# Attention layer with residual and layer norm on one Trainium2 core: variance plus eps and the negative mean made by VectorE instead of GpSimd

## The chip, the core and the metric

The program runs on 1 core of a Trainium2 chip. The metric is the device time of one execution in microseconds (us), as the median of several runs; before the change it is 438.73 us (three runs, 438.71 to 438.87). The profile is of one further execution.

Engine names are those of the profile: PE is TensorE's matmuls (PEld its weight loads), DVE VectorE, ACT ScalarE, POOL GpSimd, SP SyncE. ACTq and SPq are the queues on which ACT and SP issue instructions such as DMAs. L589 is line 589 of the kernel before.

## What is computed

Two graph attention layers over 2048 rows of 256 numbers, then a residual and a layer norm (cut to what matters):

```python
def _gat_layer(x, W, adj):
    Wh, Ws = jnp.split(x @ W, 2, axis=-1)
    a = jax.nn.softmax(Wh @ Ws.T, axis=-1) * adj
    return jax.nn.leaky_relu(a @ Wh + x, 0.01)

y = x
for l in range(2):
    y = _gat_layer(y, W_stack[l], adj)
z = x + y
out = (z - mean(z)) / sqrt(var(z) + 1e-05)      # over the 256 numbers of a row
```

The change touches only the last line.

## The kernel before

**Tiles.** The 2048 rows are 16 tiles of 128 (T = 16), one row to a partition. For a tile s, `score` on PE makes the 128x2048 scores in four banks of 512 in PSUM, with every operand split into a rounded part and a rest (hi and lo), three matmuls a product. `weigh` multiplies the transposed probabilities of a tile with the values. PE does score(s), then weigh(s-2), in both layers.

**What happens to tile s.** DVE takes the maximum of each bank (`maximum`, L570) and negates it (`negate_max`, L575). ACT makes the exponentials (`exponentials`, L434). DVE multiplies each of the four chunks with the adjacency (`mask`, L589; called masks 0 to 3 here), in place, both inputs in SBUF. After each mask three quadrants are moved by DMAs on SP's queue (`move_quadrants`, L209) and the fourth on ACT's queue (`move_last_quadrants`, L447), so that DVE's 32x32 transposes (`transpose_probs`, L606) complete the transposition two steps later. ACT rounds each transposed chunk (`round_probsT`, L414) and POOL makes its rest (`split_probsT`, L276; called splits 0 to 3), for which PE waits in `weigh` (L922).

**Three steps after its scores** a tile is finished: ACT scales the low part (`scale_pv_lo`, L403), POOL adds x (`add_x`, L281), DVE adds the high part (`add_values`, L620) and makes the leaky relu (`leaky_relu`, L632). In the second layer POOL adds the first x (`add_resid`, L286), DVE gathers the statistics (`statistics`, L638) and aggregates them into mean and variance, `mean_var` (`aggregate`, L646, one 128x2 result). From these POOL makes four results of 128x1, each with both inputs in SBUF: the negative mean (`negative_mean`, L301), variance plus eps (L291) and its power -0.5, `inv_std` (L296), both in `inverse_std`, and their product, `shift` (`shift_of_mean`, L307). ACT normalises with `inv_std` and `shift` a step later (`normalise`, L420), and SP stores the tile (`store_out`, L215).

**What sets the order.** Nothing is scheduled by a planner: each engine has its stream written out by hand, and semaphores order the streams against each other. One step of each engine in the second layer, for tile s, is:

- POOL (`step`, L310): the rest of the next tile's queries (`split_y`, L271, which waits for ACT's `yT_hi`, L395); `add_x(s-3)`; splits 0 and 1 of s-2; `add_resid(s-3)`; splits 2 and 3; then `negative_mean`, `inverse_std` and `shift_of_mean` of s-3.
- DVE (`step`, L670): four transposes of s-2, `invert_sum` (L594, L597); maximum 0, `add_values(s-3)`, maximum 1, `leaky_relu(s-3)`, maxima 2 and 3, the negated maximum; `statistics(s-3)`; mask 0, `aggregate(s-3)`, masks 1, 2, 3. Ahead of mask 0 it waits for the statistics' own semaphore and for `shift` of an earlier tile, whose `mean_var` is written over.
- ACT (`step`, L451): `round_y(s+1)`; `scale_pv_lo(s-3)`; `normalise(s-4)`; four roundings of s-2; four exponentials of s; then, mask by mask, the issue of the last quadrants.

Tiles 4 to 13 are loops over pairs of tiles (on DVE, in the second layer, 6 to 13), the others are written out. The tiles 13, 14 and 15 of the second layer are normalised by DVE at the end (L652), with `mean_var` and `inv_std` and no shift; tile 15's transposes are done by PE (`transpose_last`), its rests by DVE (`rest_of_last`, L614), and its last values by `last_tile` (L659).

Of the kernel before, what the change touches and what calls it, by code (L numbers as in the profile page):

```python
# [7 lines left out]
ALU = mybir.AluOpType  # L8
# [3 lines left out]
P = 128  # L12
# [3 lines left out]
EPS = 1e-05  # L16


def gat_resnorm_kernel(nc: bass.Bass, x: bass.AP, adj: bass.AP, W: bass.AP, out: bass.AP):
# [27 lines left out]
    with ExitStack() as ctx:  # L47
# [40 lines left out]
        neg_mean = sb("neg_mean", [P, 2])  # L88
        shift = sb("shift", [P, 2])
        minus_half = sb("minus_half", [P, 1])  # L90
        minus_one = sb("minus_one", [P, 1])
        eps = sb("eps", [P, 1])
        normed = sb("normed", [P, 2, D])

        w_loaded = [sem(f"w_loaded{l}") for l in range(L)]
# [155 lines left out]
        def _(pool):  # L251
# [2 lines left out]
            nc.gpsimd.affine_select(out=ident[:], in_=ident[:], compare_op=ALU.not_equal, fill=1.0,  # L254
                                    base=0, pattern=[[-1, P]], channel_multiplier=1).then_inc(consts_ready, 1)
            nc.gpsimd.memset(minus_half[:], -0.5).then_inc(consts_ready, 1)
            nc.gpsimd.memset(minus_one[:], -1.0).then_inc(consts_ready, 1)
            nc.gpsimd.memset(eps[:], EPS).then_inc(consts_ready, 1)
            pool.wait_ge(consts_ready, 5)

            def split_wa(l):
                pool.wait_ge(w_loaded[l], 16)
# [24 lines left out]
                                        ALU.add).then_inc(resid_ready, 1)  # L287

            def inverse_std(t, b):
                pool.wait_ge(mean_var_ready, t + 1)  # L290
                nc.gpsimd.tensor_tensor(var_eps[:, b:b + 1], mean_var[:, b, 1:2], eps[:],  # L291
                                        ALU.add).then_inc(var_eps_ready, 1)
                pool.wait_ge(var_eps_ready, t + 1)
                if not (isinstance(t, int) and t < 2):
                    pool.wait_ge(normed_ready, t - 1)
                nc.gpsimd.tensor_tensor(inv_std[:, b:b + 1], var_eps[:, b:b + 1], minus_half[:],  # L296
                                        ALU.pow).then_inc(inv_std_ready, 1)

            def negative_mean(t, b):
                pool.wait_ge(mean_var_ready, t + 1)  # L300
                nc.gpsimd.tensor_tensor(neg_mean[:, b:b + 1], mean_var[:, b, 0:1], minus_one[:],  # L301
                                        ALU.mult).then_inc(neg_mean_ready, 1)

            def shift_of_mean(t, b):
                pool.wait_ge(neg_mean_ready, t + 1)
# [4 lines left out]
            def step(l, s, b, split_next=True, values=True, finishing=True):  # L310

                if split_next:
                    split_y(l, s + 1, 1 - b)
                if finishing:
                    add_x(l, s - 3, 1 - b)
                if values:
                    split_probsT(l, s - 2, 0)
                    split_probsT(l, s - 2, 1)
                if finishing and l == L - 1:
                    add_resid(s - 3, 1 - b)  # L320
                if values:
                    split_probsT(l, s - 2, 2)
                    split_probsT(l, s - 2, 3)
                if finishing and l == L - 1:
                    negative_mean(s - 3, 1 - b)
                    inverse_std(s - 3, 1 - b)
                    shift_of_mean(s - 3, 1 - b)

# [207 lines left out]
        def _(dve):  # L536
# [41 lines left out]
            def mask(l, s, b, finishing=False):  # L578
                g = l * T + s
                dve.wait_ge(adj_loaded[b], 8 * (g - b) + 16)  # L580
                for c in range(C):
                    chunk = probs[:, c * BANK:(c + 1) * BANK].rearrange("p (m r) -> p m r", r=2 * BLK)
                    allowed = adj_sb[:, b, :].rearrange("p (m c r) -> p c m r", c=C, r=2 * BLK)[:, c, :, :]
                    if natural(l, s):
                        allowed = adj_sb[:, b, c * BANK:(c + 1) * BANK].rearrange("p (m r) -> p m r", r=2 * BLK)
                    dve.wait_ge(probs_ready, C * g + c + 1)
                    if c == 0 and l == L - 1 and finishing:
                        await_statistics(s)
                    nc.vector.tensor_tensor(chunk, chunk, allowed, ALU.mult).then_inc(masked, 1)  # L589
                    if c == 0 and l == L - 1 and finishing:  # L590
                        aggregate(1 - b)

            def invert_sum(l, t, b):
                nc.vector.tensor_reduce(row_sum[:, b:b + 1], bank_sum[:, b, :], AX_X,  # L594
# [44 lines left out]

            def await_statistics(s):  # L640
                dve.wait_ge(stats_ready, s - 2)
                if not (isinstance(s, int) and s < 5):
                    dve.wait_ge(shift_ready, s - 4)

            def aggregate(b):
                nc.vector.bn_aggr(mean_var[:, b, :], stats[:, b, :]).then_inc(mean_var_ready, 1)  # L646

            def normalise(t, b):
                if not (isinstance(t, int) and t < 2):
# [20 lines left out]
            def step(l, s, b, values=True, finishing=True, scoring=True):  # L670
                last = l == L - 1
                first = isinstance(s, int)
                if values:
                    transpose_probs(l, s - 2, b)
                    invert_sum(l, s - 2, b)
                if scoring:
                    maximum(l, s, b, 0)
                if finishing:
                    add_values(l, s - 3, 1 - b)
                if scoring:  # L680
                    maximum(l, s, b, 1)
                if finishing:
                    leaky_relu(l, s - 3, 1 - b)
                if scoring:
                    for c in range(2, C):
                        maximum(l, s, b, c)
                    negate_max(l, s, b)
                    if first and s == 2:
                        wh_rest(l, U - 1)
                if last and finishing:  # L690
                    statistics(s - 3, 1 - b)
                    if not scoring:
                        await_statistics(s)
                        aggregate(1 - b)
                if scoring:
                    mask(l, s, b, finishing)

# [20 lines left out]
            for l in range(L):  # L718
                last = l == L - 1
                wh_rest(l, 3)  # L720
                step(l, 0, 0, values=False, finishing=False)
                wh_rest(l, 4)
                wh_rest(l, 5)
                step(l, 1, 1, values=False, finishing=False)
                wh_rest(l, 6)
                if l == 0:
                    m_rest(1)
                step(l, 2, 0, finishing=False)
                step(l, 3, 1)
                if last:  # L730
                    step(l, 4, 0)
                    step(l, 5, 1)
                with dve.Fori(3 if last else 2, T // 2 - 1) as u:
                    for b in range(2):
                        step(l, 2 * u + b, b)
                step(l, T - 2, 0)
                if last:
                    step(l, T - 1, 1)
                    step(l, T, 0, scoring=False)
                    invert_sum(l, T - 1, 1)  # L740
                    for j in range(C):
                        rest_of_last(j)
                    add_values(l, T - 2, 0)
                    leaky_relu(l, T - 2, 0)
                    statistics(T - 2, 0)
                    dve.wait_ge(normed_ready, T - 3)
                    normalise(T - 3, 1)
                    await_statistics(T + 1)
                    aggregate(0)
                    last_tile()  # L750
                    statistics(T - 1, 1)
                    dve.wait_ge(stats_ready, T)
                    aggregate(1)
                    normalise(T - 2, 0)
                    normalise(T - 1, 1)
                else:
                    transpose_probs(l, T - 3, 1)
                    invert_sum(l, T - 3, 1)
                    add_values(l, T - 4, 0)
                    maximum(l, T - 1, 1, 0)  # L760
                    leaky_relu(l, T - 4, 0)
                    for c in range(1, C):
                        maximum(l, T - 1, 1, c)
                    negate_max(l, T - 1, 1)
                    keys_rest(l + 1, 0)
                    keys_rest(l + 1, 1)
                    mask(l, T - 1, 1)
                    step(l, T, 0, scoring=False)
                    for u in range(2, 6):
                        keys_rest(l + 1, u)  # L770
                    step(l, T + 1, 1, scoring=False)
                    store_y(l + 1, 0)
                    store_y(l + 1, 1)
                    keys_rest(l + 1, 6)
                    add_values(l, T - 1, 1)
                    leaky_relu(l, T - 1, 1)
                    store_y(l + 1, 2)
                    wh_rest(l + 1, 0)
                    wh_rest(l + 1, 1)
                    keys_rest(l + 1, 7)  # L780
                    wh_rest(l + 1, 2)
                    store_y(l + 1, 3)
# [237 lines left out]
```

## Time and profile before

| what | value |
|---|---|
| median of 3 runs | 438.73 us (438.71 to 438.87) |
| the profiled execution | 437.71 us |
| its span, first to last instruction | 435.8 us |
| granted TensorE clock over the span | 0.999 |
| POOL L276, the splits | 124 instructions, 168.4 us busy, mean 1385 ns |
| DVE L589, the masks | 128 instructions, 109.9 us busy, mean 905 ns |
| HBM read, written | 36.70 MB, 2.10 MB |

Busy time is time in which an engine has an instruction under way, waiting for a port included; a span of the profile is a little shorter than the time of the execution, which has what lies before the first and after the last instruction too. A row such as `[0.94 <-ACT yT_hi L395]` says that the engine was idle for 0.94 us ahead of the instruction and that ACT's write of `yT_hi` ended that.

### The profile page before, as it was taken

The page shows a single profiled execution, that of the slowest core. Times are in us where ns is not written, and L with a number is a line of the kernel's source. Part 1 is how long each engine was busy: PE and PEld are TensorE (multiplying, and loading weights), DVE is VectorE, ACT ScalarE, POOL GpSimd, SP SyncE. Part 2 cuts the span into 40 slices and gives each one's busy share as a digit, 9 for nine tenths or more (in the row PEclk, how much of TensorE's full clock was granted, in tenths as well). Part 3 has the DMA queues.
Part 4 walks back from the last instruction along what each step waited for, and adds up shares of the span by engine and source line. Part 5 has one row for each costly group of instructions (what it writes and reads, how often), then busy time and mean ns, then how long its engine had stood idle before and what let it go on. Part 6 is the DMA issues. An engine that isn't in the chain of part 4 may idle for free.

```text
span 435.8 us, 8059 instructions
## 1 busy us (share of the span) xinstructions
PE 423.8 (97%) x2234; PEld 358.7 (82%) x2234; DVE 346.6 (80%) x626; ACT 213.7 (49%) x507; POOL 258.9 (59%) x273
## 2 busy tenths in 40 slices
PE   8999999999999999999999999999999999999994
PEld 7888888888888888888888878787888888888774
DVE  3635799989898888898544678999999999999965
ACT  4523465555454545545423355545555555555550
POOL 2110166656565656664641025888889989888882
PEclk9999999999999999999999999999999999999999
DMA  8402767676666666766400276657666666676401
GB/s 287 195 0 60 208 188 205 182 199 186 199 186 199 184 200 184 202 182 193 134 0 2 66 211 185 196 178 211 198 203 192 203 193 202 194 202 190 121 12 38
DMA packets 33399, 71.62 MB, mean 164 GB/s; under 512 B 8800, under 2 KB 12896, under 8 KB 29280
## 3 DMA queue, kind: packets, MB, share of 16 engines
q1 hardware_dynamic: 27424, 63.20, 48.4%
q10 hardware_dynamic: 5952, 8.13, 7.4%
q8 instruction: 11, 0.18, 0.2%
q14 instruction: 12, 0.10, 0.1%
HBM read 36.70 MB, written 2.10 MB: 89 GB/s over the span
## 4 chain that ended last, share of the span: by engine, by line
PE 52%; DVE 17%; POOL 12%; issue 8%; ACTq 4%; ACT 3%; DMA 1%; DVEq 1%; POOLq 1%; SPq 0%
PE pv L912 13%; DVE probs L589 10%; POOL probsT_lo L276 7%; PE scores L881 7%; PE scores L882 7%; PE scores L880 7%; PE pv L922 7%; ACTq L447 3%; POOL resid L286 2%; PE scores L858 2%; POOL pv_lo L281 2%; DVE bank_max L570 2%; PE scores L860 2%; PE scores L859 2%; DVE probsT L606 1%
## 5 line engine op out<-in xcount | busy, mean ns | idle before, releaser
L276 POOL TENSOR_TENSOR probsT_lo<-probsT,probsT_hi 128x512 fp32r<-128x512 f32 x124 | 168.4, 1385 | 3.9 <-ACT probsT_hi L414 3.9
L912 PE MATMUL pv<-wh,probsT_hi 128*128 128x512 f32 x496 | 135.0, 394 | 0.4 <-ACT probsT_hi L414 0.3
L589 DVE TENSOR_TENSOR probs<-probs,adj_sb 128x512 f32<-128x512 f32 x128 | 109.9, 905 | 19.4 <-ACT probs L434 17.2
L434 ACT ACTIVATE probs<-scores,neg_max 128x512 f32<-128x512 f32 x128 | 86.4, 688 | 75.6 <-DVE neg_max L575 75.2
L271 POOL TENSOR_TENSOR yT_lo<-yT,yT_hi 128x256 fp32r<-128x256 f32 x32 | 23.7, 741 | 131.9 <-ACT yT_hi L395 131.9
L880 PE MATMUL scores<-keys_hi,yT_hi 128*128 128x512 f32 x256 | 100.3, 392 | 1.0 <-ACT probs L434 1.0
L881 PE MATMUL scores<-keys_lo,yT_hi 128*128 128x512 f32 x256 | 100.0, 391 | 0.0
L882 PE MATMUL scores<-keys_hi,yT_lo 128*128 128x512 f32 x256 | 99.9, 390 | 0.0
L912 PEld LDWEIGHTS pv<-wh,probsT_hi 128*128 128x128 f32 x496 | 86.6, 189 | 13.7 <-issue 0.8
L922 PEld LDWEIGHTS pv<-wh,probsT_lo 128*128 128x128 f32 x512 | 76.3, 188 | 18.8 <-POOL probsT_lo L276 9.6
L570 DVE TENSOR_REDUCE bank_max<-scores 128x1 f32<-128x512 f32 x128 | 84.9, 683 | 7.6 <-PE scores L882 7.2
L922 PE MATMUL pv<-wh,probsT_lo 128*128 128x256 f32 x512 | 83.7, 285 | 1.8 <-POOL probsT_lo L276 0.8
L606 DVE STREAM_TRANSPOSE probsT<-moved 128x512 f32<-128x512 f32 x124 | 76.9, 674 | 0.0
L414 ACT CAST probsT_hi<-probsT 128x512 fp32r<-128x512 f32 x124 | 68.1, 618 | 6.3 <-DVE probsT L606 6.3
L880 PEld LDWEIGHTS scores<-keys_hi,yT_hi 128*128 128x128 f32 x256 | 48.1, 188 | 10.5 <-issue 1.2
L882 PEld LDWEIGHTS scores<-keys_hi,yT_lo 128*128 128x128 f32 x256 | 48.1, 188 | 10.3
L881 PEld LDWEIGHTS scores<-keys_lo,yT_hi 128*128 128x128 f32 x256 | 48.0, 188 | 9.1
L395 ACT CAST yT_hi<-yT 128x256 fp32r (+1 forms) x32 | 13.1, 409 | 72.2 <-PE scores L882 45.7
L281 POOL TENSOR_TENSOR pv_lo<-pv_lo,x_all 128x256 f32<-128x256 f32 x31 | 23.0, 741 | 18.5 <-ACT pv_lo L403 18.5
L434 ACT ACTIVATION_READ_ACCUMULATOR probs<-scores,neg_max 128x1 f32 x128 | 25.9, 203 | 0.0
L550 DVE TENSOR_TENSOR keys_lo<-tp,keys_hi 128x512 fp32r<-128x512 f32 x16 | 10.5, 686 | 16.9 <-ACT keys_hi L370 16.9
L557 DVE TENSOR_TENSOR wh<-pv,wh 128x512 fp32r<-128x512 f32 x16 | 10.9, 689 | 13.5 <-ACT wh L375 13.5
(85 smaller groups left out, 376.8 us busy)
## 6 DMA issues: line engine op xcount, KB each, us to landing
adj_sb<-in_adj_dram SPq DMA_DIRECT2D x32, 1024.0 KB, 5.2
moved<-probs SPq DMA_DIRECT2D x372, 64.0 KB, 2.0
moved<-probs ACTq DMA_DIRECT2D x124, 64.0 KB, 2.3
out_dram<-normed SPq DMA_DIRECT2D x16, 128.0 KB, 4.9
moved<-in_L_gnn_W_stack_dram SPq DMA_DIRECT2D x2, 512.0 KB, 6.3
x_all<-in_x_dram SPq DMA_DIRECT2D x2, 512.0 KB, 5.9
x_all<-in_x_dram SPq DMA_DIRECT2D x1, 768.0 KB, 8.1
x_all<-in_x_dram SPq DMA_DIRECT2D x1, 256.0 KB, 2.9
```

The lines of the kernel that those rows point to most:

```text
L276: nc.gpsimd.tensor_tensor(probsT_lo[:, j, :], probsT[:, j, :], probsT_hi[:, j, :].bitcast(F32), ALU.subtract).then_inc(probsT_split, 1)
L281: nc.gpsimd.tensor_tensor(pv_lo[:, b, :], pv_lo[:, b, :], x_all[:, l, t, :], ALU.add).then_inc(pv_rest_ready, 1)
L414: nc.scalar.copy(probsT_hi[:, j, :], probsT[:, j, :]).then_inc(probsT_hi_ready, 1)
L434: nc.scalar.activation(probs[:, c * BANK:(c + 1) * BANK], scores[:, c, :], ACT.Exp, bias=neg_max[:, b:b + 1], accum_out=bank_sum[:, b, c:c ...
L570: nc.vector.tensor_reduce(bank_max[:, b, c:c + 1], scores[:, c, :], AX_X, ALU.max).then_inc(bank_max_ready, 1)
L589: nc.vector.tensor_tensor(chunk, chunk, allowed, ALU.mult).then_inc(masked, 1)
L606: nc.vector.transpose(probsT[:, j, :].rearrange("p (i a q) -> p a i q", i=JB, a=A), moved[:, b, :, (j // 2) * D:(j // 2 + 1) * D].rearrang ...
L880: nc.tensor.matmul(dst, yT_hi[:, b, k, :], hi, start=(k == 0), stop=False)
L881: nc.tensor.matmul(dst, yT_hi[:, b, k, :], lo, start=False, stop=False)
L882: mm = nc.tensor.matmul(dst, yT_lo[:, b, k, :], hi, start=False, stop=(k == K - 1))
L912: nc.tensor.matmul(pv[:, b, :], hi, wh[:, m, :], start=first and i == 0, stop=False)
L922: mm = nc.tensor.matmul(pv[:, b, 0:D], lo, wh[:, m, 0:D], start=False, stop=final and i == JB - 1)
```

## The change

The two constant tiles `minus_one` and `eps`, their memsets, POOL's addition of eps and POOL's negative mean are taken out. DVE gets both as operations with an immediate scalar: variance plus eps behind mask 1, the negative mean behind mask 2, and variance plus eps alone behind `aggregate` at the three places where no mask follows. POOL keeps the power and the product. The wait on `shift` moves from the front of mask 0 to the negative mean.

```diff
@@ POOL
-            nc.gpsimd.memset(minus_one[:], -1.0).then_inc(consts_ready, 1)
-            nc.gpsimd.memset(eps[:], EPS).then_inc(consts_ready, 1)
-            pool.wait_ge(consts_ready, 5)
+            pool.wait_ge(consts_ready, 3)
@@ POOL, inverse_std
-                pool.wait_ge(mean_var_ready, t + 1)
-                nc.gpsimd.tensor_tensor(var_eps[:, b:b + 1], mean_var[:, b, 1:2], eps[:],
-                                        ALU.add).then_inc(var_eps_ready, 1)
                 pool.wait_ge(var_eps_ready, t + 1)
...
-            def negative_mean(t, b):
-                pool.wait_ge(mean_var_ready, t + 1)
-                nc.gpsimd.tensor_tensor(neg_mean[:, b:b + 1], mean_var[:, b, 0:1], minus_one[:],
-                                        ALU.mult).then_inc(neg_mean_ready, 1)
@@ POOL, step
-                    negative_mean(s - 3, 1 - b)
                     inverse_std(s - 3, 1 - b)
                     shift_of_mean(s - 3, 1 - b)
@@ DVE, mask
                     nc.vector.tensor_tensor(chunk, chunk, allowed, ALU.mult).then_inc(masked, 1)
-                    if c == 0 and l == L - 1 and finishing:
-                        aggregate(1 - b)
+                    if l == L - 1 and finishing:
+                        if c == 0:
+                            aggregate(1 - b)
+                        elif c == 1:
+                            variance_plus_eps(s - 3, 1 - b)
+                        elif c == 2:
+                            negative_mean(s - 3, 1 - b)
@@ DVE
             def await_statistics(s):
                 dve.wait_ge(stats_ready, s - 2)
-                if not (isinstance(s, int) and s < 5):
-                    dve.wait_ge(shift_ready, s - 4)
...
+            def variance_plus_eps(t, b):
+                dve.wait_ge(mean_var_ready, t + 1)
+                if not (isinstance(t, int) and t < 2):
+                    dve.wait_ge(inv_std_ready, t - 1)
+                nc.vector.tensor_scalar(var_eps[:, b:b + 1], mean_var[:, b, 1:2], EPS, None,
+                                        ALU.add).then_inc(var_eps_ready, 1)
+
+            def negative_mean(t, b):
+                dve.wait_ge(mean_var_ready, t + 1)
+                if not (isinstance(t, int) and t < 2):
+                    dve.wait_ge(shift_ready, t - 1)
+                nc.vector.tensor_scalar(neg_mean[:, b:b + 1], mean_var[:, b, 0:1], -1.0, None,
+                                        ALU.mult).then_inc(neg_mean_ready, 1)
@@ DVE, step without scores (tile 13)
                         aggregate(1 - b)
+                        variance_plus_eps(s - 3, 1 - b)
@@ DVE, the end
                     aggregate(0)
+                    variance_plus_eps(T - 2, 0)
                     last_tile()
                     statistics(T - 1, 1)
                     dve.wait_ge(stats_ready, T)
                     aggregate(1)
+                    variance_plus_eps(T - 1, 1)
                     normalise(T - 2, 0)
                     normalise(T - 1, 1)
```

## Rows read from the trace of the kernel before

**Rows 1.** The page: busy times by engine, and the chain that ended last.
```profile
PE 423.8 (97%) x2234; PEld 358.7 (82%) x2234; DVE 346.6 (80%) x626; ACT 213.7 (49%) x507; POOL 258.9 (59%) x273
...
PE 52%; DVE 17%; POOL 12%; issue 8%; ACTq 4%; ACT 3%; DMA 1%; DVEq 1%; POOLq 1%; SPq 0%
```

**Rows 2.** Who waited for whom: us in total, times, longest us.
```profile
PEld pv L922 <- POOL probsT_lo L276: 9.6, 23, 0.7
...
DVE pv_sum L659 <- PE pv L922: 0.8, 1, 0.8
```

**Rows 3.** The chain that ended last, first and second layer: start, us, what.
```profile
110.10 0.91 PE pv L912 x4
...
121.17 0.91 PE pv L912 x4
...
321.04 1.15 DVE probs L589
...
332.41 1.15 DVE probs L589
```

**Rows 4.** Timeline, tile s=6: DVE's masks one by one, ACT's last quadrant. Columns: start us, us, what.
```profile
309.83 1.13 DVE L589 TENSOR_TENSOR probs<-probs,adj_sb 128x512 f32<-128x512 f32 x1 [0.20 <-ACT probs L434]
310.88 0.17 DVE L646 BATCH_NORM_AGGREGATE mean_var<-stats 128x2 f32<-128x6 f32 x1
310.98 1.68 DVE L589 TENSOR_TENSOR probs<-probs,adj_sb 128x512 f32<-128x512 f32 x1
312.58 0.68 DVE L589 TENSOR_TENSOR probs<-probs,adj_sb 128x512 f32<-128x512 f32 x1
313.19 0.68 DVE L589 TENSOR_TENSOR probs<-probs,adj_sb 128x512 f32<-128x512 f32 x1
314.11 0.58 ACTq L447 DMA_DIRECT2D moved<-probs  x1
```

**Rows 5.** Timeline of the same stretch, POOL.
```profile
309.12 1.29 POOL L276 TENSOR_TENSOR probsT_lo<-probsT,probsT_hi 128x512 fp32r<-128x512 f32 x1
310.37 1.74 POOL L276 TENSOR_TENSOR probsT_lo<-probsT,probsT_hi 128x512 fp32r<-128x512 f32 x1
312.06 0.64 POOL L301 TENSOR_TENSOR neg_mean<-mean_var,minus_one 128x1 f32<-128x1 f32 x1
312.67 0.65 POOL L291 TENSOR_TENSOR var_eps<-mean_var,eps 128x1 f32<-128x1 f32 x1
313.47 0.80 POOL L296 TENSOR_TENSOR inv_std<-var_eps,minus_half 128x1 f32<-128x1 f32 x1 [0.16 <-POOL var_eps L291]
...
315.55 0.75 POOL L271 TENSOR_TENSOR yT_lo<-yT,yT_hi 128x256 fp32r<-128x256 f32 x1 [0.94 <-ACT yT_hi L395]
```

**Rows 6.** Timeline behind the last masks, tile 13: DVE and POOL, then PE.
```profile
423.88 0.18 DVE L646 BATCH_NORM_AGGREGATE mean_var<-stats 128x2 f32<-128x6 f32 x1
...
424.14 0.19 POOL L291 TENSOR_TENSOR var_eps<-mean_var,eps 128x1 f32<-128x1 f32 x1 [0.76 <-DVE mean_var L646]
...
424.41 0.55 POOL L296 TENSOR_TENSOR inv_std<-var_eps,minus_half 128x1 f32<-128x1 f32 x1
...
424.94 0.39 PE L922 MATMUL pv<-wh,probsT_lo 128*128 128x256 f32 x1 [0.51 <-DVE probsT_lo L614]
```

**Rows 7.** Timeline, DVE, second layer's tile 0: four masks, no POOL work.
```profile
244.55 2.63 DVE L589 TENSOR_TENSOR probs<-probs,adj_sb 128x512 f32<-128x512 f32 x4 [0.92 <-ACT probs L434]
```

**Rows 8.** Timeline, tile s=7: mask 3 and ACT's issue of the last quadrant.
```profile
324.41 0.68 DVE L589 TENSOR_TENSOR probs<-probs,adj_sb 128x512 f32<-128x512 f32 x1
325.17 0.55 ACTq L447 DMA_DIRECT2D moved<-probs  x1
```

**Rows 9.** The same two, tile s=14.
```profile
403.39 0.68 DVE L589 TENSOR_TENSOR probs<-probs,adj_sb 128x512 f32<-128x512 f32 x1
404.82 0.78 ACTq L447 DMA_DIRECT2D moved<-probs  x1
```

**Rows 10.** Timeline, POOL's last additions of eps.
```profile
432.20 0.28 POOL L291 TENSOR_TENSOR var_eps<-mean_var,eps 128x1 f32<-128x1 f32 x1 [2.09 <-DVE mean_var L646]
```

More of the change, by code:

```diff
@@ L90, in gat_resnorm_kernel @@
         minus_half = sb("minus_half", [P, 1])
-        minus_one = sb("minus_one", [P, 1])
-        eps = sb("eps", [P, 1])
         normed = sb("normed", [P, 2, D])
```

## The prediction

> **What bounds the kernel now.** I read the page first [rows 1]: PE is busy 97% of the span, DVE 80%, POOL 59%, and yet the chain that ended last is only 52% PE, with 17% DVE and 12% POOL. The reader should ask where PE lets another engine set the pace. The releases [rows 2] answer: PE's weight load of L922 sat idle for POOL's split L276 23 times, 9.6 us in all. The chain of work that ended last [rows 3] shows why: over each tile of the second layer it goes round one ring, masks, ACT's issue of the last quadrant, cast `yT_hi`, POOL's `yT_lo`, `pv_lo`, two splits and `resid`, DVE's `stats`, masks again. From one mask 0 to the next it is 11.21 us (309.83 to 321.04) and then 11.37 us (to 332.41); the first layer's starts of weigh are 11.07 us apart (110.10 to 121.17). PE is within 2% of its own pace, but in the second layer this ring is the longer of the two, so a delay in it is not absorbed by PE.
>
> What runs inside it is best seen in tile s=6 [rows 4, 5]. POOL's split 2 is 309.12 to 310.41; DVE's mask 0, issued at 309.83, ends at 310.96; POOL's split 3 starts at 310.37 and ends at 312.11 (1.74 instead of 1.29 us); mask 1, issued at 310.98, ends at 312.66. The two engines take turns: mask 0 ends 0.55 us after split 2, mask 1 0.55 us after split 3, split 3 1.15 us after mask 0. These masks and all these POOL instructions read two tensors in SBUF. Then `neg_mean`, issued at 312.06, ends at 312.70, 0.05 us behind mask 1; `var_eps` ends at 313.32, 0.05 behind mask 2; `inv_std` (the power), issued at 313.47 during mask 3, ends at 314.27, 0.40 behind it. Alone they take 0.19 and 0.55 [rows 6]: each has about 0.14 us of front and then needs the other engine gone. Masks 1, 2, 3 end 0.60 and 0.61 us apart, where four masks with no POOL work near take 2.63 [rows 7], 0.65 apart in the mean. So the two small POOL operations cost the masks nothing now, and what stands behind mask 3, the transposes, has one input and does not wait for POOL.
>
> **What is taken from POOL.** In a masking step 0.64 (`neg_mean`) and 0.65 us (`var_eps`) [rows 5], in s=3 to 15, 13 times. I cost this at nothing. Its cover is POOL's own idle time: before `yT_lo` at 315.55 it has waited 0.94 us for ACT's `yT_hi` [rows 5]. Without that idle time POOL would set the ring, and the 1.3 us would be a gain in every tile. PE's last split is ahead of all of it. The two memsets at the start lie under the first loads.
>
> **What is put on DVE.** Two 128x1 operations between masks 1 and 2 and masks 2 and 3. No row has a 128x1 tensor_scalar. The nearest is `mean_var` between masks 0 and 1: mask 1 starts 0.10 us after it (310.88, 310.98 [rows 4]); I take 0.09 each. Lower end 0, if one fits in the 0.60 between masks; upper end 0.17, the duration of `mean_var`. Their waits, on `mean_var`, `inv_std` and `shift` of earlier tiles, were met long before; DVE's sequencer meets them under mask 1's 1.68 us, and what is queued behind them, masks 2 and 3 and then the transposes, could not have run. The wait on `shift` that leaves mask 0 has no worth: mask 0 has to let split 2 finish, 0.58 us after its issue.
>
> **Where the power goes.** Now it starts after mask 3 is under way. After the change it waits only for DVE's `var_eps`. With mask 1 ending at 312.66, `var_eps` starts at 312.58, mask 2 at 312.68 and ends at 313.36. POOL hears of `var_eps` 0.08 us after its end (`mean_var` ends at 424.06, L291 starts at 424.14 [rows 6]), so the power is issued near 312.85, loses to mask 2 and stands first in line when that ends. It then needs 0.40 us, to 313.76. `neg_mean` runs meanwhile; mask 3 comes behind. If the power keeps the port to its end, mask 3 ends 0.55 later, at 314.31 instead of 313.87: 0.44 us late, and I carry 0.45. If it keeps it only while it reads, mask 3 is late by the two small operations, 0.18. No row shows a two-input DVE operation issued during a power that has the port, so these are the two bounds. I take the first: both splits of [rows 5] hold a mask out to their very end, since a mask still needs 0.55 us after either, and a power is a POOL instruction with two inputs like them.
>
> On what the rows leave open there is a rule: by the Trainium skill, "SBUF — State Buffer", section "Who interferes with whom", whichever of a GpSimd operation and a DVE operation with two SBUF inputs comes first has the shared pair for the whole instruction, and the other blocks fully. By it the sum would be the 4.7 us below, by a port freed after the read 1.7; the mask-and-split turns agree with the rule, and no row here shows it for a power.
>
> **The sum.** In odd tiles (s=7 [rows 8]) ACT issues the last quadrant 0.08 us after mask 3 (325.09, 325.17), so the whole 0.45 enters the ring. In even tiles (s=6 [rows 4]) that issue stands at 314.11, behind the one before, 0.24 us after mask 3; 0.15 or so is swallowed and 0.30 enters. At s=14 the queue is 0.75 behind (mask 3 ends 404.07, issue 404.82 [rows 9]): nothing. Masks at s=3, 5, 7, 9, 11, 13 and 15: 7 x 0.45 = 3.2. At s=4, 6, 8, 10, 12: 5 x 0.30 = 1.5. At s=15 there is no quadrant to issue, but the transposes, then the casts and splits, are the chain. Together +4.7.
>
> **The tail** [rows 6, 10] has the other two placements. For tile 13 `var_eps` stands ahead of `row_sum`, the reciprocal and L614, for which PE waits 0.51 at 424.94: +0.2. For tile 15 DVE's own sum at 432.16, in place of POOL's at 432.20 of 0.28 us, lets the last power start 0.2 earlier: -0.2. For tile 14 DVE afterwards waits 0.8 us for PE's last matmul anyway [rows 2]. Net 0. The profiled execution took 437.71 us (span 435.8 and 1.9 around it), so its like would be 442.4; the median of the three runs is 438.73, 1.0 above it, and I forecast 443.4 against that median.
>
> **Rivals.** (a) *The power frees the port after reading*: the odd tiles pay 0.18, the even ones 0.09 (mask 2's 0.09 moves the issue queue): 7 x 0.18 + 5 x 0.09 = 1.7, so 440.4. For it: a POOL operation of 128x1 outlasts the mask by only 0.05, so reads are short and the power's other 0.36 is computing. Against: no sign that any POOL instruction lets go early. (b) *The additions are hidden*: 128x1 operations slip between masks at no spacing and the power reads within a gap; nothing moves, 438.7. Against: `mean_var` cost mask 1 its 0.10, though under a split. (c) *Not slower but faster*: the port is what the small POOL operations cost. Each has it for 0.05 us at the ends of masks 1 and 2; if masks 2 and 3 then start that much sooner, and the power fits in the same way, 12 x 0.1 = 1.2 us comes back and with 0.2 of the tail the time is 437.3. The place is masks 2 and 3 in every tile; it decides when they end less than 0.60 apart with the DVE additions between them. Against: 0.60 is no longer than without POOL. (d) *A worse power*: DVE's `neg_mean` itself waits for the port behind it, so mask 3 starts another 0.09 late; 12 x 0.09 on top gives 444.5. A rule would have it so: by the Trainium skill, "SBUF — State Buffer", the same section, tensor_scalar can enter a mode with both ports and then contends too; no row here shows it at one element.
>
> **How the numbers follow.** The power holding the port, (d) with it: 0.52. (a): 0.23. (b): 0.12. (c): 0.13. The likeliest case by itself runs from 442.0 (0.05 per addition, more swallowed by the ACT queue) to 445.2 ((d) and dearer additions, at 0.17 each 12 x 0.16 = 1.9 over the 4.7 at most). The range for 8 in 10 takes in (a) with additions down to 0.05 each (+0.5 to +1) and leaves out (c) and most of (b): 439.2 to 445.2. A measurement of this kernel tells about 0.2% (0.9 us) from no change. Cases over +0.9 us: the first, and (a) but for its small end: 0.74; within: (b) and the small end of (a), 0.13; faster: (c), 0.13.
>
> **What would show it.** In the changed profile: `inv_std` issued during mask 2, ending some 0.4 after it; mask 3 lasting about 1 us instead of 0.68, and ending 0.55 after the power; masks 2 and 3 of a tile ending near 0.96 apart; mask 0 to mask 0 near 11.65 instead of 11.21 and 11.37; PE's wait for split 3 longer by as much; POOL idle over 1.5 us ahead of `yT_lo`. A mask 3 of 0.68 us right behind `neg_mean` with the power overlapping it shows (a). If the ring's period stays at 11.3 though mask 3 is late, my claim that ACT's issue passes it on is wrong; if masks close up under 0.60, (c). If the issue queue of ACT or the order of split 3 and mask 0 flips, the sum by tiles fails though its terms hold.

## The result and the profile after

Against the kernel before, measured beside it, the change takes 1.0026 times as long, 95% interval 1.0017 to 1.0035: medians of 440.14 and 438.99 us, 20 runs each. It is slower by about 1.15 us (0.75 to 1.5), where 4.7 was forecast. The direction holds and the size does not. That 440.14 lies inside the stated range is owed to the room that was left in it for rival (a), not to the case that was taken, which by itself began at 442.0. The profiled execution took 439.37 us, its span is 437.4.

First the page of the changed kernel, to be read beside [rows 1].

```profile
PE 424.8 (97%) x2234; PEld 359.2 (82%) x2234; DVE 350.1 (80%) x655; ACT 213.5 (49%) x507; POOL 242.8 (56%) x242
```

POOL gave up 16 us of busy time and DVE took on 29 instructions; PE's busy share is what it was. What the change did lies in the masks. The timeline of tile s=6, DVE one instruction at a time (start us, us), beside [rows 4]:

```profile
310.54 1.21 DVE L576 TENSOR_TENSOR probs<-probs,adj_sb 128x512 f32<-128x512 f32 x1
311.76 1.69 DVE L576 TENSOR_TENSOR probs<-probs,adj_sb 128x512 f32<-128x512 f32 x1
313.37 0.14 DVE L642 TENSOR_SCALAR var_eps<-mean_var 128x1 f32<-128x1 f32 x1
313.43 0.68 DVE L576 TENSOR_TENSOR probs<-probs,adj_sb 128x512 f32<-128x512 f32 x1
314.03 0.14 DVE L649 TENSOR_SCALAR neg_mean<-mean_var 128x1 f32<-128x1 f32 x1
314.09 0.68 DVE L576 TENSOR_TENSOR probs<-probs,adj_sb 128x512 f32<-128x512 f32 x1
...
314.91 0.57 ACTq L434 DMA_DIRECT2D moved<-probs  x1
```

And POOL in the same stretch, beside [rows 5]:

```profile
309.90 1.29 POOL L272 TENSOR_TENSOR probsT_lo<-probsT,probsT_hi 128x512 fp32r<-128x512 f32 x1
311.15 1.74 POOL L272 TENSOR_TENSOR probsT_lo<-probsT,probsT_hi 128x512 fp32r<-128x512 f32 x1
313.67 0.85 POOL L289 TENSOR_TENSOR inv_std<-var_eps,minus_half 128x1 f32<-128x1 f32 x1 [0.77 <-DVE var_eps L642]
314.66 0.19 POOL L295 TENSOR_TENSOR shift<-neg_mean,inv_std 128x1 f32<-128x1 f32 x1
316.35 0.74 POOL L267 TENSOR_TENSOR yT_lo<-yT,yT_hi 128x256 fp32r<-128x256 f32 x1 [1.49 <-ACT yT_hi L382]
```

The reader is to see three things. The turns of masks 0 and 1 with splits 2 and 3 are as before. The power is issued while mask 2 runs (313.67) and ends at 314.52, 0.41 behind the end of mask 2 at 314.11. And mask 3 does not wait for it: it starts at 314.09, lasts 0.68 us as mask 2 did, and ends at 314.77, although the power is under way until 314.52. What is new between the masks is only DVE's own: 0.06 us from each small operation's start to the mask behind it. Masks 1, 2 and 3 end 0.66 us apart, where it was 0.60 and 0.61.

The ring, in the chain that ended last (start us, us, what), beside [rows 3]:

```profile
310.54 0.61 DVE probs L576
...
321.80 0.58 DVE probs L576
...
333.17 0.61 DVE probs L576
```

Two tiles take 22.63 us from mask 0 to mask 0, where it was 22.58 (309.83 to 332.41). Mask 3 is 0.12 us later behind mask 1 in every tile from s=3 on, and half of that or less reaches the period: from one mask 1's end to the next, the mean over s=6 to 13 is 0.06 us longer out of even tiles (11.20 and 11.26) and 0.03 out of odd ones (11.37 and 11.39). In ACT's queue nearly all of it is lost. In s=6 the last quadrant's issue now starts 0.14 us behind mask 3 (314.77, 314.91) instead of 0.24. Tile s=7, mask 3 and that issue, beside [rows 8]:

```profile
325.35 0.67 DVE L576 TENSOR_TENSOR probs<-probs,adj_sb 128x512 f32<-128x512 f32 x1
...
326.06 0.51 ACTq L434 DMA_DIRECT2D moved<-probs  x1
```

It starts 0.03 behind the mask (326.03, 326.06) and lasts 0.51, where it was 0.08 behind and 0.55: there too the issue queue had been slower than the masks: the last two issues of this tile started 0.64 us apart before (324.53, 325.17), the masks ended 0.60 apart.

What reaches the period out of an even tile comes mostly by another way, DVE's own stream. Behind the masks come the transposes, two maxima and the leaky relu, and this last one, with both inputs in SBUF, takes turns with POOL's split 1. The leaky relu and split 1 in the step of s=9, before and then after:

```profile
340.63 0.47 DVE L632 SCALAR_TENSOR_TENSOR resid<-pv_sum 128x256 f32<-128x256 f32 x1
340.76 1.49 POOL L276 TENSOR_TENSOR probsT_lo<-probsT,probsT_hi 128x512 fp32r<-128x512 f32 x1
```

```profile
341.59 0.41 DVE L624 SCALAR_TENSOR_TENSOR resid<-pv_sum 128x256 f32<-128x256 f32 x1
341.62 1.52 POOL L272 TENSOR_TENSOR probsT_lo<-probsT,probsT_hi 128x512 fp32r<-128x512 f32 x1
```

Split 1 ends 1.15 and 1.14 us behind the leaky relu (341.10 and 342.25, 342.00 and 343.14), as split 3 does behind mask 0. The later DVE runs against POOL, the longer split 1 lasts, and all of POOL's ring behind it is later. This is so in the steps of odd tiles, which belong to the periods out of even ones. There the leaky relu was issued 0.13 us ahead of split 1 and is now 0.03 ahead. Once it comes second, it has to wait for the whole split (experiments 3 and 8).

The tail, beside [rows 6] and [rows 10]. Behind the last masks, tile 13:

```profile
425.27 0.18 DVE L636 BATCH_NORM_AGGREGATE mean_var<-stats 128x2 f32<-128x6 f32 x1
...
425.48 0.15 DVE L642 TENSOR_SCALAR var_eps<-mean_var 128x1 f32<-128x1 f32 x1
...
425.55 0.15 DVE L586 TENSOR_REDUCE row_sum<-bank_sum 128x1 f32<-128x4 f32 x1
...
426.54 0.74 PE L929 MATMUL pv<-wh,probsT_lo 128*128 128x256 f32 x4 [0.71 <-DVE probsT_lo L606]
```

At the end, tile 15:

```profile
433.53 0.18 DVE L636 BATCH_NORM_AGGREGATE mean_var<-stats 128x2 f32<-128x6 f32 x1
433.75 0.15 DVE L642 TENSOR_SCALAR var_eps<-mean_var 128x1 f32<-128x1 f32 x1
433.83 0.41 DVE L656 TENSOR_SCALAR normed<-resid,mean_var,inv_std 128x256 f32<-128x256 f32 x1
433.98 0.67 POOL L289 TENSOR_TENSOR inv_std<-var_eps,minus_half 128x1 f32<-128x1 f32 x1 [2.35 <-DVE var_eps L642]
...
434.75 0.41 DVE L656 TENSOR_SCALAR normed<-resid,mean_var,inv_std 128x256 f32<-128x256 f32 x1 [0.51 <-POOL inv_std L289]
```

PE waits 0.71 us for DVE's first rest instead of 0.51: the +0.2 of the tail is there. Of the -0.2 only 0.06 came: from the last aggregate's start to the last normalise it is now 1.22 us (433.53 to 434.75), and was 1.28 (431.94 to 433.22, both starts in the trace before). The power needs 0.67 instead of 0.55. It ends at 434.65, 0.41 behind DVE's normalising of tile 14, as it ends 0.41 behind a mask: by that likeness the normalising, a tensor_scalar of 256 elements, had kept it out.

### The profile page after: what moved, and what is told of

The parts are those of the page before. It is cut to its first block, busy times and chain, and to the rows that moved or that the text cites. A ratio compares the mean times of both kernels' runs of the same rounds, so it can differ in the third digit from the quotient of the medians.

```text
span 437.4 us, 8069 instructions
## 1 busy us (share of the span) xinstructions
PE 424.8 (97%) x2234; PEld 359.2 (82%) x2234; DVE 350.1 (80%) x655; ACT 213.5 (49%) x507; POOL 242.8 (56%) x242
## 4 chain that ended last, share of the span: by engine, by line
PE 53%; DVE 18%; issue 11%; POOL 9%; ACT 3%; ACTq 2%; DVEq 1%; POOLq 1%
PE pv L919 13%; DVE probs L576 7%; PE scores L888 7%; PE scores L889 7%; PE pv L929 7%; PE scores L887 7%; POOL probsT_lo L272 5%; DVE bank_max L557 3%; DVE probsT L598 3%; ACTq L434 2%; POOL resid L282 2%; PE scores L865 2%; PE scores L867 2%; PE scores L866 2%; POOL pv_lo L277 2%
## 5 line engine op out<-in xcount | busy, mean ns | idle before, releaser
L576 DVE TENSOR_TENSOR probs<-probs,adj_sb 128x512 f32<-128x512 f32 x128 | 114.3, 927 | 19.1 <-ACT probs L421 17.3
L289 POOL TENSOR_TENSOR inv_std<-var_eps,minus_half 128x1 f32<-128x1 f32 x16 | 13.4, 840 | 15.2 <-DVE var_eps L642 15.2
```

## The experiments

**Theory A**, formed on the profile after: a power is short for the port; each DVE addition moves the masks behind it by 0.06 us; ACT's queue swallows most of that; the tail has 0.15 us of its own. **Rivals**: B, the tail is all of the cost; C, what is taken from POOL matters; D, DVE instructions cost wherever they stand; H, a POOL instruction does keep the port, and one element is too short to show it; E, something beyond A's terms.

Theory A knew one way for the lateness, through ACT's queue; the one through the leaky relu stands in the same rows and is taken up below where it decides something.

The "pair" below is the mean time that two tiles take, from the end of a mask 1 to the one two tiles on, s=6 to 13, from each profile's own DVE rows: 22.56 us before, 22.64 after.

**1. One addition instead of two.**

```diff
+                        elif c == 1:
+                            variance_plus_eps(s - 3, 1 - b)
-                        elif c == 2:
-                            negative_mean(s - 3, 1 - b)
@@ POOL, step
+                    negative_mean(s - 3, 1 - b)
                     inverse_std(s - 3, 1 - b)
```

(POOL has its constant -1 again, and the wait on `shift` stands ahead of mask 0 as before.)

> DVE makes variance plus eps (behind mask 1 and in the tail); POOL keeps the negative mean, at its old place. Theory A (each DVE addition makes the masks behind it 0.06 us later, the ring takes the part that ACT's issue queue does not swallow, and the tail has 0.15 us of its own): masks 2 and 3 end 0.66 and 0.60 after the one before, mask 3 is 0.06 later, nearly all swallowed; +0.3 to +0.7 us against the kernel before. Rival B (only the tail costs): +0.15 with the loop unchanged, and the same as the full change otherwise. Rival C (POOL instructions behind the power's place matter): mask spacing longer than 0.66 somewhere.

Measured 1.0007 (0.9993 to 1.0021), +0.3 us. Masks end 0.66 and 0.60 apart and a pair takes 22.59 us. It agrees with A in spacing and time, and is too small to reject the others by its time.

**2. The loop without the tail.**

```diff
@@ POOL, the end (the same for T - 2 and T - 1)
+                    add_eps(T - 3, 1)
                     inverse_std(T - 3, 1)
@@ DVE
-                        variance_plus_eps(s - 3, 1 - b)
-                    variance_plus_eps(T - 2, 0)
-                    variance_plus_eps(T - 1, 1)
```

> The change in the mask loop alone; in the tail (tiles 13, 14, 15) POOL adds eps as in the kernel before. Theory A: mask spacing as in the full change, and the time between the last aggregate of tile 13 and the first L614 back to the 0.34 us of before; +0.7 to +1.0 us against the kernel before. Rival B (only the tail costs): 0 within 0.3 us.

Measured 1.0013 (1.0001 to 1.0026), +0.6 us (0.04 to 1.1), a little under A's +0.7 to +1.0. The stretch from aggregate to L614 is back at 0.34 us. B expected 0 within 0.3 us, and the interval does not exclude that. The rows do: a pair takes 22.65 us with the tail as before, so the loop has a cost of its own.

**3. Eight additions instead of two.**

```diff
                             variance_plus_eps(s - 3, 1 - b)
+                            for i in range(3):
+                                nc.vector.tensor_scalar(spare[:, i:i + 1], mean_var[:, 1 - b, 1:2], EPS, None,
+                                                        ALU.add).then_inc(spared, 1)
```

(and the same three behind the negative mean)

> The change, with three more 128x1 tensor_scalar behind each of the two, into spare columns: eight DVE additions per masking step instead of two. Theory A: each takes 0.06 us between the masks, so mask 3 ends about 0.48 us later than before; ACT's queue swallows 0.1 to 0.2 of that in each tile, so 12 x 0.3 to 0.38 = +3.6 to +4.6 us in all against the kernel before. Rival B (the tail): +1.2 as the change. A spacing above 0.06 each would say that an addition is dearer when it stands behind another.

Measured 1.0136 (1.0118 to 1.0153), +6.0 us. This run shows that DVE's lateness behind mask 1 is what costs. Its timeline in tile s=7, DVE and then POOL, from the step's leaky relu on:

```profile
319.06 1.47 DVE L634 SCALAR_TENSOR_TENSOR resid<-pv_sum 128x256 f32<-128x256 f32 x1
...
322.90 1.58 DVE L578 TENSOR_TENSOR probs<-probs,adj_sb 128x512 f32<-128x512 f32 x1 [0.62 <-ACT probs L423]
...
324.50 0.65 DVE L578 TENSOR_TENSOR probs<-probs,adj_sb 128x512 f32<-128x512 f32 x1
325.08 0.14 DVE L652 TENSOR_SCALAR var_eps<-mean_var 128x1 f32<-128x1 f32 x1
...
325.20 0.20 DVE L587 TENSOR_SCALAR spare<-mean_var 128x1 f32<-128x1 f32 x2
325.33 0.67 DVE L578 TENSOR_TENSOR probs<-probs,adj_sb 128x512 f32<-128x512 f32 x1
```

```profile
320.70 0.73 POOL L284 TENSOR_TENSOR resid<-resid,x_all 128x256 f32<-128x256 f32 x1 [0.46 <-DVE resid L634]
321.39 1.30 POOL L274 TENSOR_TENSOR probsT_lo<-probsT,probsT_hi 128x512 fp32r<-128x512 f32 x1
322.65 1.29 POOL L274 TENSOR_TENSOR probsT_lo<-probsT,probsT_hi 128x512 fp32r<-128x512 f32 x1
```

Four additions take 0.25 us (325.08 to 325.33), 0.06 each, so mask 3 is 0.49 later than before; that part is as expected. The total is 1.4 us over the upper end expected, and the rows show why. In the step of every odd tile the leaky relu now comes behind split 1, waits for it and lasts 1.47 us instead of 0.50. POOL's `resid` waits 0.46 us for it, and so mask 0 is issued so late (322.90) that split 3 too goes ahead (322.65, lasting 1.29 instead of 1.74) and mask 0 has to outwait it. From mask 0 to mask 0 the period into such a tile is 12.6 us and the one out of it 11.1, where they were 11.2 and 11.4; the pair is 23.72 us. A late DVE pays the port once more through the order in which the two engines reach it.

**4. The additions behind mask 3.**

```diff
-                        elif c == 1:
-                            variance_plus_eps(s - 3, 1 - b)
-                        elif c == 2:
-                            negative_mean(s - 3, 1 - b)
+                        elif c == 3:
+                            variance_plus_eps(s - 3, 1 - b)
+                            negative_mean(s - 3, 1 - b)
```

> Both DVE additions behind mask 3 and ahead of the transposes; the tail as in the change. Theory A: masks end 0.60 apart again, mask 3 and ACT's issues are as before, the transposes start 0.12 later and DVE's idle time ahead of the statistics covers that: only the tail's +0.15 is left, 0 to +0.4 us against the kernel before. Rival B (the tail): the same. Rival D (any two more instructions on DVE cost their 0.12 us per step because DVE is the ring's bound): +1.2 to +1.6 us, as the change or more.

Measured 1.0004 (0.9991 to 1.0017), +0.2 us. Masks end 0.60 apart again. It has as many DVE instructions as the change, tail included; D expected +1.2 to +1.6 and is out at that size. But the additions are not free here, as A had it: the pair is 22.61 us, 0.05 over before, and all of it lies in the periods out of even tiles (11.26 instead of 11.20). In the step of s=9 the leaky relu is again only 0.03 us ahead of split 1 (343.31, 343.34). So the way through the leaky relu does not need late masks, and it is some two thirds of what the change costs the pair.

**5. The additions between masks 0 and 1.**

```diff
                         if c == 0:
                             aggregate(1 - b)
-                        elif c == 1:
                             variance_plus_eps(s - 3, 1 - b)
-                        elif c == 2:
                             negative_mean(s - 3, 1 - b)
@@ tile 13: eps on POOL again
-                        variance_plus_eps(s - 3, 1 - b)
```

> Both DVE additions directly behind the aggregate, between mask 0 and mask 1, where mask 1 waits for POOL's split 3 anyway; tile 13's eps on POOL as in the kernel before, tiles 14 and 15 on DVE as in the change. Theory A: masks 1, 2, 3 end 0.60 apart, mask 1 still ends 0.55 behind split 3, periods as before, the last normalise about 0.05 sooner: -0.3 to +0.3 us against the kernel before. Rival D (two more DVE instructions in the step cost wherever they stand): +0.5 to +1.2 us. Where split 3 goes ahead of mask 0 the additions are in the open, 0.2 to 0.3 us in that tile.

Measured 1.0011 (1.0001 to 1.0022), +0.5 us, with medians 0.2 us apart (439.05, 438.88); A expected -0.3 to +0.3, D from +0.5 on. The DVE timeline of s=7:

```profile
321.50 0.17 DVE L642 BATCH_NORM_AGGREGATE mean_var<-stats 128x2 f32<-128x6 f32 x1
321.70 0.15 DVE L648 TENSOR_SCALAR var_eps<-mean_var 128x1 f32<-128x1 f32 x1
321.79 0.15 DVE L655 TENSOR_SCALAR neg_mean<-mean_var 128x1 f32<-128x1 f32 x1
321.86 1.43 DVE L584 TENSOR_TENSOR probs<-probs,adj_sb 128x512 f32<-128x512 f32 x1
```

Mask 1 is issued 0.36 us behind the aggregate instead of 0.09 and lasts 1.43 us instead of 1.69: its wait for split 3 took up the two additions and their wait on the aggregate. Behind it masks end 0.60 apart. The pair is 22.56 us, as before, so D is out in these tiles. The excess over A lies in one tile, s=14, where split 3 stands ahead of mask 0 and mask 1 has nothing to wait for: there mask 1 starts 0.35 us behind the aggregate (401.52, 401.87) instead of 0.09, and the period into that tile is 11.59 us instead of 11.32. These 0.3 us were expected for such a tile and left out of A's total. (The profile's span, 435.5 us, is short because the irregular period from s=4 to s=5, see 10 and 11, happened to be 11.2 us in it.)

**6. POOL relieved, DVE untouched.**

```diff
-                    negative_mean(s - 3, 1 - b)
-                    inverse_std(s - 3, 1 - b)
+                    power_alone(s - 3, 1 - b)      # of mean_var[:, b, 1:2], no eps
                     shift_of_mean(s - 3, 1 - b)    # mean_var[:, b, 0:1] times inv_std
```

This kernel leaves out eps in the masking steps' tiles, and the sign of the mean.

> The kernel before with POOL's addition of eps and negative mean left out in the masking steps and nothing put on DVE: the power is of the bare variance, the product has the mean with its sign; the tail is as before. It shows what taking the two from POOL is worth. Theory A: nothing, since POOL waits 0.9 us for ACT behind them: -0.3 to +0.3 us. Rival C (the port that they take costs the masks): masks 2 and 3 end less than 0.60 apart, -1.2 us.

Measured 1.0005 (0.9992 to 1.0018). Masks 1 to 3 end 0.60 and 0.62 apart: no closer than before. The interval excludes the -1.2 us of C. What the change takes from POOL is worth nothing, in both ways in which it could have been.

**7 and 8. A wide power and a wide product on POOL**, in the changed kernel, one execution each:

```diff
+                    nc.gpsimd.tensor_tensor(wide[:, 2, :], wide[:, 0, :], wide[:, 1, :],
+                                            ALU.pow).then_inc(wide_done, 1)     # 8: ALU.mult
                 nc.gpsimd.tensor_tensor(inv_std[:, b:b + 1], var_eps[:, b:b + 1], minus_half[:],
                                         ALU.pow).then_inc(inv_std_ready, 1)
```

> The change, with one more power on POOL, of 128x64 constants into a spare tile, ahead of the power of the variance in each masking step (and the waits that order it). It is first in line when mask 2 ends. Theory A (a POOL instruction gives the port back when its operands are read, and computes after that): mask 3 is late by 0.1 us at most although the wide power lasts longer. Rival H (it keeps the port to its end; a single element ends its hold too soon to be seen): mask 3 ends 0.55 us behind the end of the wide power, and lasts as long as that makes it.

> The same with a product of 128x64 in place of the power. Theory A: mask 3 is late by the time that the product reads, 0.1 to 0.2 us, no less than under the power. Rival H: mask 3 ends 0.55 us behind the product's end. Beside the wide power it tells whether the computing time of a POOL instruction holds a mask out.

The timeline with the wide power, POOL and then DVE (mask 2, mask 3, the first transpose):

```profile
340.23 10.95 POOL L294 TENSOR_TENSOR wide<-wide 128x64 f32<-128x64 f32 x1 [0.69 <-DVE var_eps L651]
```

```profile
340.07 0.67 DVE L585 TENSOR_TENSOR probs<-probs,adj_sb 128x512 f32<-128x512 f32 x1
340.73 0.74 DVE L585 TENSOR_TENSOR probs<-probs,adj_sb 128x512 f32<-128x512 f32 x1
341.40 0.70 DVE L607 STREAM_TRANSPOSE probsT<-moved 128x512 f32<-128x512 f32 x1
```

The power lasts 10.95 us, to 351.18, and mask 3, with two inputs in SBUF like it, runs from 340.73 to 341.47 in the midst of it. It is 0.06 us longer than the 0.68 of a free mask: the time to read 64 elements, by all signs, since with the product, of 0.70 us, it is the same 0.06 (0.1 to 0.2 was expected):

```profile
326.21 0.70 POOL L294 TENSOR_TENSOR wide<-wide 128x64 f32<-128x64 f32 x1 [1.36 <-DVE var_eps L651]
```

```profile
326.05 0.68 DVE L585 TENSOR_TENSOR probs<-probs,adj_sb 128x512 f32<-128x512 f32 x1
326.71 0.74 DVE L585 TENSOR_TENSOR probs<-probs,adj_sb 128x512 f32<-128x512 f32 x1
```

H is out. What the masks need of the port is given back when the operands are read, and the computing does not hold it. (The first kernel's time, 557.3 us, is set by the 10.95 us of POOL in every step. The second's, 443.2 us, shows the turn lost as in experiment 3: mask 3 is only 0.07 us later than in the change, and yet in the steps of odd tiles from s=7 on the leaky relu comes behind split 1 and lasts 1.5 us; the pair is 23.35 us.)

**9. The tail alone.**

```diff
@@ DVE, the kernel before with
                         aggregate(1 - b)
+                        variance_plus_eps(s - 3, 1 - b)
...
                     aggregate(0)
+                    variance_plus_eps(T - 2, 0)
...
                     aggregate(1)
+                    variance_plus_eps(T - 1, 1)
```

(On POOL the addition of eps is left in the masking steps alone.)

> The kernel before with the change's tail: in the masking steps POOL makes both, in tiles 13, 14 and 15 DVE adds eps. Theory A: the masks and the ring as before; the first L614 0.21 us later after tile 13's aggregate, the last normalise 0.05 sooner after PE's end: +0.16 us, measured -0.2 to +0.5. Rival B (the whole cost is the tail): +1.0 or more.

Measured 0.9997 (0.9983 to 1.0011): B's +1.0 is out. By its rows L614 starts 0.55 us behind the aggregate instead of 0.34, and the last normalise 3.16 behind PE's end instead of 3.22, as in the change.

**10 and 11. The change again, and the kernel before against itself.** Both unedited.

> The change as it is, once more, beside the kernel before and the null run. Theory A by its terms: 0.04 us a tile in the ring, 0.5 in all, and 0.16 in the tail: +0.7 us. Rival E (something beyond these terms that single profiles scatter over, at tile 4 or 14): +1.15 us or more again, and the period at s=4 or s=14 longer than in the other profiles.

> The kernel before against itself, as a null: 0, and its ratio's distance from 1 says how far the other comparisons of this call may be off; its profile shows how far the periods at s=4 and s=14 scatter with nothing changed (11.2 to 12.5 and 10.5 to 11.5 us so far).

Measured 1.0016 (0.9999 to 1.0032) and 0.9990 (0.9975 to 1.0005). The change is again slower in the median, by 0.7 us against the kernel before, with an interval that just takes in 1, and by 0.95 us between the two medians here (439.67, 438.72). The kernel before against itself is 0.4 us off 1, so comparisons of some 12 runs, as experiments 1, 2, 4, 5, 6 and 9 are, carry about that much doubt. The profiles show where an execution scatters: the period from s=4 to s=5 is 11.2 to 12.5 us in six profiles with masks 0.60 apart and 11.2 to 12.9 in the others. In the profiles of both kernels of the first comparison an issue of ACT's queue stood long there, 1.21 and then 1.68 us, where the same issues of tile s=6 take 0.58 and 0.66:

```profile
290.88 1.21 ACTq L447 DMA_DIRECT2D moved<-probs  x1
```

```profile
290.25 1.68 ACTq L434 DMA_DIRECT2D moved<-probs  x1
```

Behind that place the profiles scatter little, and their rows give the sum that the times alone cannot. From the end of mask 1 of tile 5 to the end of the span:

| kernel | us |
|---|---|
| before, before again, experiment 6 | 134.56, 134.35, 134.49 |
| the change, the change again | 135.36, 135.23 |
| the loop without the tail (2) | 135.14 |
| the tail alone (9) | 134.49 |
| additions behind mask 3 (4) | 134.99 |
| additions between masks 0 and 1 (5) | 134.86 |

Equal kernels differ by up to 0.2 us here, so the 0.15 us of the tail alone (from mask 1 of tile 15 to the end, 21.78 instead of 21.63) does not show in the whole stretch. The change costs 0.8 us in this stretch, and 0.05 more in the period from s=3 to s=4 (11.17, 11.22).

## Why the prediction was wrong in size

**The view of the kernel held.** The ring was the bound, PE was not, and a delay on DVE behind mask 1 does reach the time: experiment 3 adds 0.49 us to each tile's masks and 6 us to the whole. What POOL gives up is worth nothing, because POOL waits for ACT: that wait grew from 0.94 to 1.49 us (s=6), and experiment 6 has no gain.

**The step that failed** is "If the power keeps the port to its end ... I take the first". The order of events was as worked out: `var_eps` behind mask 1, the power issued during mask 2 and ended 0.41 behind it. But mask 3 was never held out. The argument was by likeness to the splits, which hold a mask out to their end. They read 512 elements and read almost to their end; the power reads one and then computes. The turn-taking rows could not tell "to its end" from "while it reads", and the row that could have leaned the choice was there: a small POOL operation outlasted the mask by 0.05 us, so its read is that short. It was put under rival (a) and given 0.23.

The rule of the Trainium skill ("SBUF — State Buffer", section "SBUF: two separate sides"), that the first comer has the shared pair for the whole instruction, agrees with the splits of 512 elements (a mask ends 0.55 us behind them, before and after). It does not agree with the wide power: of 10.95 us, mask 3 lost 0.06. Here the measurement decides, and the sum by that rule, +4.7, was wrong by the same step.

**Of the other terms:** an addition costs 0.06 us, taken as 0.09 within bounds of 0 and 0.17. The odd tiles were said to pass everything on; they lose about 0.09 us of it in ACT's queue (0.05 at its start, 0.04 by a shorter issue) and pass 0.03. The even ones lose nearly all of their 0.12 there and pay 0.06 all the same, mostly through the leaky relu and split 1, a way that the prediction does not have: it took the DVE stream behind mask 3 to be clear of POOL, which is true of the transposes and not of what follows them. That is 0.5 us over the tiles up to s=14, where rival (a) had 1.7 for all. Tile 15 passes its 0.12 on whole, as was said. The tail is +0.15 where 0 was worked out: +0.2 as said, and only -0.06 of the -0.2, since the last power now meets DVE's normalising of tile 14. Together the terms give 0.8, and the rows of both profiles of the change 0.8 to 0.9. The first comparison says 0.75 to 1.5, the second 0.7. Whether late masks also make the irregular period from s=4 to s=5 longer is not settled: it was 11.2 to 12.9 us with them and 11.2 to 12.5 without.

**The rivals:** (a) was the mechanism of the power, and the additions cost less than it had. That its 440.4 us is so near the measured 440.14 is in part luck: its 1.7 us for the tiles was nearly three times too much, its tail of 0 too little, and the kernel before ran 0.26 us slower beside the change than in the three runs that it started from. (b) is out, since the masks moved apart. (c) is out by experiment 6. Of (d), the neg_mean that waits for the port behind the power, nothing is seen: it starts at 314.03, 0.14 us long as everywhere.

## What to carry to other kernels

In this kernel a POOL instruction held a mask out for as long as it read, not for as long as it ran. Before assuming a hold, look at the shortest instruction on that port and at how long it outlasts its opponent. A delay worked out on one engine is worth only what the next queue in the ring lets through, so take the spacing at which that queue issues (0.64 us here) beside the spacing of what it waits for (0.60): the difference is swallowed first. Small work is free where an instruction waits for the port anyway, as between masks 0 and 1 in the loop, and only there: in tile 14, where mask 1 had nothing to wait for, it cost 0.3 us. And follow the late engine on to its next turn at the port: behind mask 3, where DVE idles later, two additions still cost 0.06 us in every other tile. The leaky relu was 0.13 us ahead of its opponent at that turn and is now 0.03 ahead; in experiments 3 and 8, where it came second, it lasted 1 us longer.

## What the runs showed of the hardware

A 128x1 tensor_scalar on DVE adds 0.06 us to the stream in which it stands, also four in a row (0.25 us), although each is recorded with 0.14 us; behind an operation whose result it needs it starts 0.03 us after that ends (321.67, 321.70). A power on POOL took 0.36 us more than a product at one element and 10.95 us at 64, some 0.17 us an element, with the port free for a mask during all but some 0.06 us of it. And a DVE tensor_scalar of 128x256 with one SBUF tensor, the final normalising, kept by all signs a POOL power out to its end (it ended 0.41 us behind, as behind a mask), which those of 128x1 did not visibly do.
